# Projection of batches 1 to 3 between the turns of attention, first block prepared there, feed-forward unrolled on TensorE

### What does this kernel compute?

```python
x = x + layernorm(attn(layernorm(x)))          # x: 4 batches x 1024 tokens x 256, 16 heads of 16
x = x + layernorm(ffn(layernorm(x)))
# attn: q, k, v and output weights binarised: Wb = mean(|W|) * sign(W), bias added; softmax(q k^T / 4) v
# ffn:  h = silu(x w1^T * s1) * (x w2^T * s2)  # 256 -> 1024, weights in (-1, 0, 1)
#       h = gelu(h h1^T * sh1); h = gelu(h h2^T * sh2); h w3^T * s3   # 1024 -> 1024 -> 1024 -> 256
```

### What was edited?

The projection stage now handles the two blocks of batch 0 only. The blocks of batches 1 to 3 are projected within attention of the batch ahead of them: each block's work is cut into pieces that stand at fixed turns of a window of 28 turns, on TensorE, VectorE, GpSimd (square roots as powers, squares, bias) and the DMA queue. The bound and its flag are set for each batch. The weights' chunks are loaded and checked every 13 turns and no longer every 16. `y_ps` has one bank of 512 columns where it had two; the other bank takes all of the projection's results. In the last batch's turns the first feed-forward block is prepared. Attention is unrolled on every engine; TensorE's feed-forward blocks are unrolled too, and its branch on exact weights is turned round. The quads of a batch are loaded as before, two buffers in turn, the first quad of the next batch while the present batch still runs.

```diff
+QUADS_OF_BATCH = HEADS // QUAD
+BATCH_BLOCKS = SEQ // BLK
+HALVES = QUADS * BATCH_BLOCKS
+TURNS_OF_BATCH = QUADS_OF_BATCH * BATCH_BLOCKS * ST
+FIRST_WINDOW, WINDOW = 4, 28
+AT_NORM, AT_TURN, AT_QK, AT_V, AT_SUM, AT_TOP, AT_SPREAD = 2, (3, 4), (6, 9, 12, 15), (17, 19), 21, 23, 25
...
+            for n in range(BATCH_BLOCKS):
+                store(n)
-            with sp.Fori(0, BATCH - 2) as b:
-                body(b, True)
-            body(BATCH - 2, False, (range(0, 2), range(2, 3)))
...
-        y_ps = ctx.enter_context(nc.psum_tensor("y_ps", [P, SEQ], F32))
+        y_ps = ctx.enter_context(nc.psum_tensor("y_ps", [P, BLK], F32))
+        p_ps = ctx.enter_context(nc.psum_tensor("p_ps", [P, BLK], F32))
...
+        def window(t):
+            u = min(max(t - FIRST_WINDOW, 0) // WINDOW, BATCH_BLOCKS - 1)
+            return u, t - FIRST_WINDOW - u * WINDOW
...
+            def store_part(b, u, n, m):
+                slot = m % 2
+                sp.wait_ge(lo_done, QK * n + m + 1)
+                scr, cc = (q_rows, m) if m < CT else (k_rows, m - CT)
+                for s, src in enumerate((part_hi, part_lo)):
+                    sp.dma_start(scr[s, b, :, cc, u * BLK:(u + 1) * BLK], src[:, slot, :])\
+                        .then_inc(part_stored[slot], 16)
...
+                for t in range(TURNS_OF_BATCH):
+                    turn = b * TURNS_OF_BATCH + t
+                    if turn and turn % ST == 0:
+                        n = turn // ST - 1
+                        store_y(n)
+                        g = n // BATCH_BLOCKS + 2
+                        if n % BATCH_BLOCKS and g < QUADS and g % QUADS_OF_BATCH:
+                            load_quad(sp, q_scr, k_scr, v_scr, quads, g, g % 2)
+                            load_shift(g, m_loaded[g % 2])
+                    if b + 1 < BATCH:
+                        projected(b + 1, t)
+                    else:
+                        prepared(t)
+                    if turn % 13 == 4 and turn // 13 < QUADS:
+                        load_w(turn // 13)
+            store_y(HALVES - 1)
...
+            def ln_rstd(n):
+                pool.wait_ge(var_done, TILES * (n + 1))
+                pool.tensor_tensor(std[:, :], mean_var[:, :, 1], eps_row[:, :], ALU.add).then_inc(std_done, 1)
+                pool.wait_ge(std_done, n + 1)
+                pool.tensor_tensor(rstd[:, :], std[:, :], power[:, :], ALU.pow).then_inc(rstd_done, 1)
...
+            def pv(turn):
+                n, s = divmod(turn, ST)
+                g = n // BATCH_BLOCKS
+                pe.wait_ge(probs_ready, PAIRS * (turn + 1))
+                if s == 0 and n:
+                    pe.wait_ge(y_copied, n)
                 for j in range(QUAD):
-                    i = pe.matmul(y_ps[32 * j:32 * j + VCOLS, tb * BLK:(tb + 1) * BLK],
-                                  v_st[u][:, s, VCOLS * j:VCOLS * (j + 1)],
-                                  probs[m % 2][j // 2][:, j % 2, :],
+                    i = pe.matmul(y_ps[32 * j:32 * j + VCOLS, :], v_st[g % 2][:, s, VCOLS * j:VCOLS * (j + 1)],
+                                  probs[turn % 2][j // 2][:, j % 2, :],
...
+            def turn_x(b, u, n, c):
+                pe.wait_ge(norm_done, TILES * (n + 1))
+                if c:
+                    pe.wait_ge(x_read, CT * n + 1)
+                elif u:
+                    pe.wait_ge(norms_read, n)
+                elif b > 1:
+                    pe.wait_ge(column_done, 2 * (b - 1))
+                for t in range(TILES):
+                    i = pe.transpose(p_ps[:, t * P:(t + 1) * P], xb[:, t, c * P:(c + 1) * P], ident[:, :])
+                i.then_inc(x_turned, 1)
+            def project_qk(n, m):
+                pe.wait_ge(x_read, CT * (n + 1))
+                if m:
+                    pe.wait_ge(qk_read, QK * n + m)
+                for c in range(CT):
+                    w = signs[:, m // CT, c, (m % CT) * P:(m % CT + 1) * P]
+                    pe.matmul(p_ps[:, :], w, x_hi[:, c, :], start=(c == 0), stop=False)
+                    i = pe.matmul(p_ps[:, :], w, x_lo[:, c, :], start=False, stop=(c == CT - 1))
+                i.then_inc(qk_done, 1)
+            def project_v(n, i):
...
+                if t in (36, 38):
+                    project_y((t - 36) // 2)
+                if t in (51, 53):
+                    turn_x1((t - 51) // 2)
+                if t == 57:
+                    turn_bits()
...
+                for t in range(TURNS_OF_BATCH):
+                    turn = b * TURNS_OF_BATCH + t
+                    scores(turn)
+                    if turn:
+                        pv(turn - 1)
+                    if b + 1 < BATCH:
+                        projected(b + 1, t)
+                    else:
+                        prepared(t)
+            pv(TURNS - 1)
...
+            for turn in range(TURNS):
+                if turn >= 2:
+                    act.wait_ge(pv_done, turn - 1)
+                for pp in range(PAIRS):
+                    a = PAIRS * turn + pp
+                    act.wait_ge(scored, a + 1)
+                    act.activation(probs[turn % 2][pp][:, :, :], s_ps[a % 3][:, :, :], ACT.Exp,
+                                   scale=SCALE).then_inc(probs_ready, 1)
...
+            def copy_y(n):
+                dve.wait_ge(pv_done, ST * (n + 1))
+                if n >= 2:
+                    dve.wait_ge(y_stored[n % 2], 16 * (n // 2))
+                dve.tensor_copy(y_sb[n % 2][:, :], y_ps[:, :]).then_inc(y_copied, 1)
+            def check_w(i):
+                if i % 2 == 0:
+                    dve.wait_ge(w_loaded, 16 * (i // 2 + 1))
+                dve.wait_ge(low_bits_done, 2 * i)
+                dve.tensor_scalar(low_bits[:, :], W[:, i * W_HALF:(i + 1) * W_HALF].bitcast(I32), LOW_BITS,
+                                  None, ALU.bitwise_and).then_inc(low_bits_done, 1)
+                dve.wait_ge(low_bits_done, 2 * i + 1)
+                dve.tensor_reduce(w_bits[:, i:i + 1], low_bits[:, :], AX.X, ALU.max).then_inc(low_bits_done, 1)
...
+            def split_x(n, c):
+                dve.wait_ge(x_turned, CT * n + c + 1)
+                dve.tensor_copy(x_hi[:, c, :], p_ps[:, :]).then_inc(x_hi_done, 1)
+                dve.wait_ge(x_hi_done, CT * n + c + 1)
+                dve.tensor_tensor(x_lo[:, c, :], p_ps[:, :], x_hi[:, c, :].bitcast(F32), ALU.subtract)\
+                    .then_inc(x_read, 1)
+            def split_qk(n, m):
+                slot, k = m % 2, QK * n + m + 1
+                dve.wait_ge(qk_done, k)
+                if k > 2:
+                    dve.wait_ge(square_done, k - 2)
+                dve.tensor_scalar(qk[slot][:, :], p_ps[:, :], const.alpha[:, m:m + 1], const.bias[:, m:m + 1],
+                                  ALU.mult, ALU.add).then_inc(qk_read, 1)
+                dve.wait_ge(qk_read, k)
+                if k > 2:
+                    dve.wait_ge(part_stored[slot], 16 * 2 * ((k - 1) // 2))
+                dve.tensor_copy(part_hi[:, slot, :].bitcast(F32R), qk[slot][:, :]).then_inc(hi_done, 1)
+                dve.wait_ge(hi_done, k)
+                dve.tensor_tensor(part_lo[:, slot, :], qk[slot][:, :], part_hi[:, slot, :], ALU.subtract)\
...
+                if t in (24, 26, 28, 30):
+                    invert_sums(dve, tail_in, 0, (t - 24) // 2)
+                if t == 32:
+                    divide_y(dve, tail_in, 0)
+                if t == 33:
+                    dve.wait_ge(tail_in.y_done, 1)
+                    dve.tensor_copy(y_hi[:, :, :], tail_in.y[:, :, :]).then_inc(y_hi_done, 1)
+                if t == 34:
+                    dve.wait_ge(y_hi_done, 1)
+                    dve.tensor_tensor(y_lo[:, :, :], tail_in.y[:, :, :], y_hi[:, :, :].bitcast(F32),
+                                      ALU.subtract).then_inc(y_lo_done, 1)
+                if t in (36, 38):
+                    i, per_bank = (t - 36) // 2, TILES // CT
+                    dve.wait_ge(proj_done, i + 1)
+                    dve.tensor_tensor(zn[:, i * per_bank:(i + 1) * per_bank, :], tokens_ps,
+                                      row_by_tile(const.alpha_row[:, 1, :], per_bank), ALU.mult).then_inc(z_scaled, 1)
+                if t == 39:
...
+                    if turn and turn % ST == 0:
+                        copy_y(turn // ST - 1)
+                    if b + 1 < BATCH:
+                        projected(b + 1, t)
+                    else:
+                        prepared(t)
+                    if turn % 13 == 3 and 2 <= turn // 13 < QUADS + 2:
+                        check_w(2 * (turn // 13 - 2))
+                        check_w(2 * (turn // 13 - 2) + 1)
+            copy_y(HALVES - 1)
...
+            def each_block():
+                for i in range(BLOCKS):
+                    step(i, i % 2, i + 1 < BLOCKS, i > 0)
+            exact = pe.value_load(tail_in.all_exact[:, :], min_val=0, max_val=1)
+            with pe.If(exact):
+                form = F32R
+                each_block()
```

(209 more changed lines are left out.)

564 lines of the change are left out of this document (334 added, 230 removed).

### What did one profiled run look like?

The page is one execution under the profiler, slowest core; times in us unless marked ns, Lnnn a source line. Parts: engine busy times, 40 slices in busy tenths (PEclk is TensorE's granted clock), DMA queues, the critical chain, the costliest instruction groups (busy, mean ns, idle before and its releaser), DMA issues.

```text
span 1318.6 us, 19216 instructions
## 1 busy us (share of the span) xinstructions
PE 1195.9 (91%) x6696; PEld 734.9 (56%) x6696; DVE 558.4 (42%) x1013; ACT 770.9 (58%) x920; POOL 35.0 (3%) x30
## 2 busy tenths in 40 slices
PE   4965999999999999964999999989999999999997
PEld 3741222222222222212788888878888878888886
DVE  7941112111111112043664766727657457475633
ACT  4955999999999999964423324224342243332421
POOL 5220000000000000000000000000000000000000
PEclk9986999999999999977999999989999989999999
DMA  5998576667777776712000101001001001010000
GB/s 159 351 274 209 111 150 129 117 117 141 129 129 129 134 153 120 156 46 64 1 33 0 45 20 34 33 2 33 32 1 64 1 30 36 1 32 1 13 4 16
DMA packets 49946, 107.19 MB, mean 81 GB/s; under 512 B 5856, under 2 KB 22624, under 8 KB 49880
## 3 DMA queue, kind: packets, MB, share of 16 engines
q1 hardware_dynamic: 49880, 106.31, 34.8%
HBM read 71.91 MB, written 45.88 MB: 89 GB/s over the span
## 4 chain that ended last, share of the span: by engine, by line
PE 51%; DVE 1%; issue 1%; ACT 0%; DVEq 0%; ACTq 0%
PE ffn_ps L1136 23%; PE ffn_ps L1137 23%; PE ffn_ps L1164 2%; PE ffn_ps L1165 2%; PE side_ps L1120 1%; PE side_ps L1129 1%; DVE ln_stats L1273 0%; DVE zn L1284 0%; DVE zn L1325 0%; DVE x L1308 0%; DVE zn L1298 0%; DVE x_lo L1315 0%; DVE zn L1301 0%; DVE zn L1335 0%; DVE ln_mean_var L1277 0%
## 5 line engine op out<-in xcount | busy, mean ns | idle before, releaser
L912 ACT ACTIVATE probs<-s_ps 128x1024 f32<-128x1024 f32 x512 | 471.5, 1131 | 25.8 <-PE s_ps L863 25.7
L1137 PE MATMUL ffn_ps<-h_lo,W 128*128 128x512 f32 x1024 | 401.1, 392 | 0.0
L1136 PE MATMUL ffn_ps<-h_hi,W 128*128 128x512 f32 x1024 | 401.1, 392 | 0.0
L872 PE MATMUL y_ps<-probs,v_st 128*17 128x512 f32 x2048 | 273.1, 605 | 37.2 <-DVE y_sb L949 10.0
L1227 ACT ACTIVATE hid<-ffn_ps,scales 128x512 f32<-128x512 f32 x128 | 81.0, 685 | 232.6 <-PE ffn_ps L1137 227.7
L1136 PEld LDWEIGHTS ffn_ps<-h_hi,W 128*128 128x128 f32 x1024 | 192.4, 188 | 42.0
L1137 PEld LDWEIGHTS ffn_ps<-h_lo,W 128*128 128x128 f32 x1024 | 192.4, 188 | 42.0
L863 PEld LDWEIGHTS s_ps<-q_st,k_st 50*128 50x128 f32 x1024 | 78.7, 187 | 240.1 <-ACT probs L912 228.0
L863 PE MATMUL s_ps<-q_st,k_st 50*128 50x512 f32 x1024 | 194.4, 453 | 14.9 <-DVE y_ps L934 9.4
L941 DVE TENSOR_SCALAR low_bits<-W 128x1408 int32 (+1 forms) x16 | 14.3, 894 | 289.5 <-DMA W<-w_scr 289.5
L1349 DVE CAST h_hi<-hid 128x512 fp32r<-128x512 f32 x128 | 53.4, 417 | 183.7 <-ACT hid L1227 183.1
(11 more groups left out here) (103 smaller groups left out, 943.2 us busy)
## 6 DMA issues: line engine op xcount, KB each, us to landing
q_st<-q_scr SPq DMA_DIRECT2D x96, 128.0 KB, 6.7
k_st<-k_scr SPq DMA_DIRECT2D x96, 128.0 KB, 7.0
w_scr<-ffn_w SPq DMA_DIRECT2D x16, 704.0 KB, 12.7
W<-w_scr SPq DMA_DIRECT2D x16, 704.0 KB, 11.6
q_scr<-part SPq DMA_DIRECT2D x16, 512.0 KB, 5.7
k_scr<-part SPq DMA_DIRECT2D x16, 512.0 KB, 6.7
y_scr<-y_sb SPq DMA_DIRECT2D x16, 512.0 KB, 3.3
v_scr<-v_aug SPq DMA_DIRECT2D x8, 544.0 KB, 5.4
```

What stands on the lines that cost most here:

```text
L872: i = pe.matmul(y_ps[32 * j:32 * j + VCOLS, tb * BLK:(tb + 1) * BLK], v_st[u][:, s, VCOLS * j:VCOLS * (j + 1)], probs[m % 2][j // 2][:, j ...
L912: act.activation(probs[m % 2][pp][:, :, :], s_ps[a % 3][:, :, :], ACT.Exp, scale=SCALE).then_inc(probs_ready, 1)
L1136: pe.matmul(bank_of(t)[:, :], w, hi[:, k, :].bitcast(form), start=(k == 0), stop=False)
L1137: mm = pe.matmul(bank_of(t)[:, :], w, lo[:, k, :].bitcast(form), start=False, stop=last)
```

### How long did it take before?

| | |
|---|---|
| median time of 3 runs | 1320.01 us (1319.6 to 1320.9) |
| time of the profiled execution, and its span | 1320.33 us, 1318.6 us |
| TensorE, ScalarE, VectorE, GpSimd busy in the span | 91%, 58%, 42%, 3% |
| mean granted TensorE clock, share of full speed | 0.967 |
| from 300 to 400 us: ScalarE, TensorE busy | 99.48 us (109 exponentials), 93.19 us |
| from 300 to 400 us: mean busy share of the 16 DMA engines | 0.73 |
| from 300 to 304 us: a turn's four score matmuls on TensorE | 0.73 us |
| longest wait of TensorE in the projection's blocks (v matmul, for VectorE, at 92.4 us) | 9.57 us |
| TensorE idle in the feed-forward by "issue" (loop code, nothing waited for) | 5.2 and 3.6 us, on two lines |

### Faster or slower?

Change in run time: -2.7%.

The changed kernel takes 1284.93 us (median of 4 runs, 1282.55 to 1286.42) beside 1320.45 us before; ratio 0.973, 95% interval 0.9712 to 0.9748. The profiled execution took 1285.64 us and spans 1283.9 us, 34.7 us less than before.

The account below looks back on a forecast made before the run. It took attention as bound by ScalarE's exponentials, with nothing overlapping ahead of it. From 1320 us it took 98 us off and put 50 us on: 1272 us, 8 times in 10 between 1242 and 1305 us.

Parts of the forecast that it names:

- 98 us off: Whole kernel: savings from earlier first scores (57 us), two gaps gone (12 and 19.8 us), unrolling and warmer clock (9 us).
- 50 us on: Attention: added cost of pieces (29 us), one-bank y accumulator (8 us), flag reads and batch borders (6 us), VectorE waits (7 us).
- the border: Between block 0's projection and the first feed-forward matmul: preparing block 0 in attention removes 19.8 us.
- the stall: TensorE's 9.98 us wait for a late VectorE copy, 12 us with the slow clock after it, goes.
- the first scores: Start of attention: with two blocks projected first, batch 0's scores start at 56 us instead of 113.58, saving 57 us.
- the same tail of 18 us: Between last projection matmul, near 38 us, and first scores: the earlier 17.9 us delay stays, giving scores at 56 us.
- the price of a piece: Attention: each projection piece of about 0.9 us delays ScalarE some 0.5 us; 54 pieces and five of preparation cost 29 us.
- TensorE has about half a microsecond spare in a turn: Attention turn of about 1.85 us: scores 0.73 and PV 1.05 us, less 0.2 us each for pipelined ends.
- the other three prices: Attention: one-bank y accumulator 8 us, flag reads and batch borders 6 us, VectorE waiting for stores behind weight loads 7 us.
- the feed-forward, 9 us forecast: Feed-forward: unrolling may save the loop pauses and a warmer clock a little, 9 us together.

### Why was the prediction right in direction and range, and wrong in four of its terms?

**Cause of the outcome.** The change is 35.5 us faster because projecting only batch 0 ahead of attention took 49.3 us off the time to the first scores, preparing the first feed-forward block within attention took 21.2 us off the border ahead of the feed-forward, the end of a stall on a late copy took 12 us, and the feed-forward became 5.8 us shorter; the work moved into attention gave back 53.6 us there, as TensorE had only 0.19 us free in a turn of 1.83 us. These terms come to the 34.7 us by which the spans differ. The 5.8 us are themselves a difference: unrolling alone took 15.6 us off the feed-forward in the kernel before, and a shift of the hidden tiles by 32 bytes gave 9.7 us back. Forecast were 98 us off, 50 us on and 1272 us in all; measured were 88 us off, 54 us on and 1284.9 us. The forecast gain of 48 us was 12.9 us too large, which the wide range (1242 to 1305 us) covers.

**Right: the border and the stall.** The preparation of the first feed-forward block in attention was to save 19.8 us; from the end of the last PV passes (the products of probabilities and v) to the first feed-forward matmul it is now 2.7 us instead of 23.8. The stall of 9.98 us on a late copy of y, with the slow clock behind it 12 us, was to go and is gone.

**Missed: the first scores, 56 us forecast, 64.3 us measured.** The step that failed is "the same tail of 18 us" behind the last projection matmul. This matmul came where it was forecast (37.4 us beside 38), but the tail is 26.9 us. In the kernel before, the q and k of quad 0 (the first four heads, with which attention starts) were loaded while the projection still ran, from 67.1 to 79.1 us, and at the end only the shift row was left, sent at 105.0 us for scores at 113.6 us. Now their data are among the last things stored: the loads go out at 48.7 us and take 8 to 9 us in the median to land, v 12.5 us, and the shift row, sent behind them at 51.9 us, comes last, at 64.3 us. With all other loads held back until after the first scores, these came at 63.6 us and the kernel took 1286.7 us, so it is the time of quad 0's own loads and no competition from the others. The trace of the kernel before could have shown it: its tail has no such load in it.

**Missed: the price of a piece.** The step that failed is "TensorE has about half a microsecond spare in a turn, so a piece delays ScalarE by some 0.5 us". The spare time is 0.19 us: a turn of scores and PV that waits for nothing takes 0.66 + 0.98 = 1.64 us beside 1.83 us for two exponentials. The prediction's estimate was that the pipelined ends take 0.2 us each off the 0.73 and 1.05 us in the profile; they take 0.07 us each. A q/k piece was also longer than the 0.9 us assumed: at 1.13 us it leaves a gap of 0.93 us on ScalarE. With the matmuls of the q/k and v pieces halved the gap was 0.47 us and the kernel took 1268.7 us; with them doubled it was 1.86 us and the kernel took 1317.7 us. The pieces come to about 44 us of gaps (50.5 us of gaps in all, less some 6 us for late copies on VectorE) instead of 29, and each gap makes the exponential behind it some 0.1 us longer, 5.5 us in all.

**Over-sized: the other three prices.** One accumulator bank, flag reads and waits for stores were to cost 8, 6 and 7 us. The gaps beyond the pieces are some 6 us: three of 1.92 us, where VectorE splits q/k ahead of the y copy, are 1 us longer than a piece explains, and two of 1.73 and 1.06 us, where the copy stood behind a weight check, come on top. Without any checks the latter two are gone from the trace; the kernel took 1283.5 us, too near to 1284.9 us to tell the two apart. No gap stands where the flags are read. So 21 us were forecast for about 6, which hid that the pieces were 15 us dearer; that the sum of 50 us came near the measured 53.6 us is luck, two errors that cancel.

**Missed: the feed-forward, 9 us forecast, 5.8 us measured, for a reason that was not seen.** The forecast counted for the loop its pauses of 8.8 us and a little clock. Unrolled alone in the kernel before, TensorE's feed-forward shrank from 691.1 to 675.5 us and the kernel to 1304.3 us: the slow clock behind the pauses had cost another 6.8 us. In the changed kernel the feed-forward takes 685.2 us, since the tiles allocated ahead of the hidden tiles are 32 bytes fewer, which moved these to a multiple of 64 bytes; with 32 unused bytes in front it took 675.1 us and the kernel 1273.7 us. The two effects are not free of the rest: with the loop put back into the changed kernel its pauses were 1.5 us each, without slow clock behind them, and the feed-forward was only 5.0 us longer in the trace. What remains open: why these pauses were shorter, and why the median stayed at 1284.9 us in spite of the 5.0 us.

### What carries over to other kernels?

To price work that is slipped into a pipelined loop, measure, from start to start, a turn of the receiving engine that waits for nothing (1.64 us of TensorE here) and compare it with the turn of the engine that sets the pace (1.83 us of ScalarE): the difference is the free room, and busy shares (93% here, with ends that overlap) do not give it. When work moves out of a prologue, look at what had been hidden behind it, as the loads that attention starts with were here. After a change in allocation, compare the mean time of matmuls that were not touched: 2 to 5 ns in each of the 2,560 that read the hidden tiles were 9.7 us.

### What did the runs show of the hardware?

- A tile's place in SBUF changes the pace of matmuls that read it: for 128x512 matmuls on `h_lo` 396 ns in the mean (394 on `h_hi`) with the tiles at a multiple of 64 bytes, 391 ns at 32 above one, with the same instructions; for the 128x256 matmuls of the last layer 283 and 281 ns beside 279 and 276 ns. The faster place is the one that is the less round. Why it is so these runs do not show, nor which of the moved tiles matters.
- The feed-forward's loop on TensorE cost 15.6 us in the kernel before, almost twice the idle time that the profile names (8.8 us). The mean of the `x_hi` matmuls, which stand at the loop's turns, was 409 ns with the loop and 391 ns unrolled (700 to 1200 us), and the granted clock of the whole stage 0.98 beside 0.99. The granted clock fell where the pauses came to 4.8 and 4.0 us at one turn of the loop (0.96 in the mean of each of the two stretches of 85 us), and stayed at 1.00 where the pause was 1.5 us.
- The first of a run of exponentials of 1,024 columns counts some 0.1 us more on ScalarE than the next: 1.94 us for two, 3.77 us for four, 29.44 us for 32.
- Matmuls in a row hide little of their ends: 0.73 us of four score matmuls and 1.05 us of eight PV matmuls in the profile take 0.66 and 0.98 us from start to start.
